# A new order of transfers and engine steps, and a projection whose last token tile is one part of 512 columns

### What does this kernel compute?

```python
xn = _layernorm(x, axis=-1)
# attention: 16 heads of 32, chunks of 128 tokens
qkv = xn @ w_qkv.T                       # split into q, k, v
q, k = _lrpe(q, theta), _lrpe(k, theta)  # concat(x*cos(theta*i), x*sin(theta*i))
# per chunk:
scores = einsum('bhid,bhjd->bhij', qi, ki) * diag_decay
o = scores @ vi + einsum('bhid,bhdv->bhiv', qi * q_decay, state)
state = block_decay * state + einsum('bhjd,bhjv->bhdv', ki * k_decay, vi)
s = y @ w_proj.T
# feed-forward, operands rounded to fp8 e4m3
g = silu(qdot(gelu(qdot(xn, w_gating[0])) * qdot(xn, w_gating[1]), w_linear))
out = x + s * g
```

### What was edited?

The x tiles are issued first, then the q weights, five gating pieces, and the k and v weights. The decay table follows load.8 and w_proj follows load.9; the linear pieces come after all gating pieces. The lists of TensorE, ScalarE, VectorE and GpSimd are reordered, and some steps change engines (scaling of pieces, high parts of weights, q times decay). The last token tile of the projection is one part of 512 columns in its own bank; it was one of 384 in the bank of the linear layer and one of 128.

```diff
--- before.py
+++ after.py
@@ -69,43 +69,43 @@
 ORDER = {
     "pe": """
         warm.0 warm.1 warm.2 xt.0 xt.1 warm.3 xt.2 xt.3 warm.4 ffn.0 spread.0 ffn.1 q.0 ffn.2 spread.1 q.1 ffn.3
-        k.0 spread.2 ffn.4 k.1 ffn.5 v.0 v.1 v.2 v.3 ffn.6 kt.0 k.2 score.0 ffn.7 k.3 ffn.8 kt.1 kv.0 ffn.9
-        score.1 kv.1 ffn.10 y.0 ffn.11 q.2 kt.2 ffn.12 kv.2 score.2 ffn.13 y.1 ffn.14 q.3 ffn.15 y.2 kt.3 lin.0
-        lin.1 score.3 kv.3 lin.2 most.0 most.1 most.2 y.3 lin.3 rest.0 rest.1 rest.2 most.3 rest.3
+        k.0 spread.2 ffn.4 k.1 ffn.5 v.0 ffn.6 v.1 v.2 v.3 k.2 kt.0 ffn.7 kv.0 score.0 ffn.8 k.3 kt.1 ffn.9
+        score.1 ffn.10 y.0 ffn.11 kv.1 q.2 kt.2 ffn.12 kv.2 score.2 ffn.13 y.1 ffn.14 q.3 kt.3 ffn.15 kv.3
+        score.3 y.2 lin.0 most.0 y.3 most.1 rest.0 rest.1 most.2 lin.1 lin.2 lin.3 rest.2 most.3 rest.3
     """,
     "act": """
-        angle.0 turn.0 angle.1 turn.1 scale.0 angle.2 angle.3 abs.0 table.0 xh.0 x8.0 x8.1 xh.1 x8.2 x8.3
-        scale.1 xh.2 xh.3 up.0 gate.0 gelu.0 gate.1 scale.2 up.1 w_high.1 w_high.2 scale.3 gate.2 scale.4 up.2
-        w_high.4 w_high.3 scale.5 w_high.6 up.3 gate.3 gelu.1 scale.7 gelu.2 gelu.3 turn.2 gate.4 up.4 scale.8
-        gelu.4 turn.3 w_high.7 gate.5 gelu.5 up.5 vtok.0 vtok.1 abs.1 table.1 vtok.2 vtok.3 abs.2 abs.3 up.6
-        k_tok.0 table.2 table.3 gate.6 gelu.6 up.7 gate.7 gelu.7 scale.100 up.8 gate.8 gelu.8 k_tok.1 scale.12
-        gate.9 up.9 gelu.9 gate.10 up.10 gelu.10 scale.104 yv.0 up.11 scale.106 scale.107 gate.11 gelu.11
-        k_tok.2 up.12 gate.12 gelu.12 gate.13 up.13 gelu.13 yv.1 up.14 gate.14 gelu.14 up.15 gate.15 gelu.15
-        yv.2 k_tok.3 ffnev.0 tanh.0 ffnev.1 tanh.1 ffnev.2 tanh.2 yv.3 ffnev.3 tanh.3
+        angle.0 turn.0 angle.1 angle.2 angle.3 turn.1 abs.0 table.0 x8.0 x8.1 xh.0 scale.0 x8.2 x8.3 xh.1 xh.2
+        xh.3 scale.2 up.0 gate.0 scale.3 w_high.1 gelu.0 up.1 gate.1 gelu.1 turn.2 turn.3 up.2 w_high.4 gate.2
+        gelu.2 scale.5 up.3 gate.3 gelu.3 scale.7 w_high.6 w_high.7 up.4 gate.4 gelu.4 w_high.10 w_high.11
+        scale.8 gate.5 gelu.5 up.5 vtok.0 scale.10 abs.1 up.6 table.1 abs.2 abs.3 vtok.1 vtok.2 table.2 vtok.3
+        table.3 gate.6 gelu.6 k_tok.0 up.7 scale.11 gate.7 gelu.7 gate.8 gelu.8 up.8 k_tok.1 up.9 gate.9 gelu.9
+        scale.101 w_high.3 gate.10 gelu.10 up.10 scale.14 yv.0 gate.11 gelu.11 up.11 scale.103 k_tok.2 gate.12
+        gelu.12 up.12 scale.104 gate.13 gelu.13 up.13 scale.107 yv.1 up.14 gate.14 gelu.14 k_tok.3 up.15 gate.15
+        gelu.15 yv.2 ffnev.0 tanh.0 yv.3 ffnev.1 tanh.1 ffnev.2 tanh.2 ffnev.3 tanh.3
     """,
     "dve": """
-        bn.0 reduce.0 clamp.0 bn.1 aggr.0 bn.2 round.0 norm.0 bn.3 norm.1 aggr.1 top.0 norm.2 norm.3 xl.0 top.1
-        xl.1 pair.0 diag.0 round.1 xl.2 xl.3 w_scale.0 w_scale.1 w_scale.2 w_high.0 w_low.0 top.2 top.3 round.2
-        pair.1 diag.1 rotq.0 w_low.1 w_low.2 round.3 w_scale.3 w_scale.4 w_scale.5 w_scale.6 w_scale.7 top.4
-        w_high.5 w_low.4 top.5 pair.2 diag.2 w_low.5 round.4 round.5 rotk.0 w_scale.8 w_scale.9 w_scale.10
-        w_high.8 w_high.9 w_high.10 w_low.8 w_high.11 w_low.9 w_low.10 w_low.11 w_scale.11 old_back.0 scale.9
-        w_low.3 w_low.6 w_low.7 reduce.1 reduce.2 reduce.3 clamp.1 v_dec.0 v_dec.1 clamp.2 clamp.3 scale.6
-        round.6 round.7 rotk.1 v_dec.2 scale.10 round.8 round.9 round.10 rotq.1 mul.0 mul.1 mul.2 rotk.2 cast.0
-        cast.1 cast.2 mul.3 cast.3 act.0 act.1 scale.11 act.2 act.3 st.0 rotk.3 scale.101 round.11 mul.4 cast.4
-        act.4 state.0 mul.5 mul.6 scale.13 mul.7 scale.102 mul.8 state.1 mul.9 cast.5 act.5 cast.6 act.6 cast.7
-        cast.8 act.7 act.8 scale.103 mul.10 round.12 round.13 round.100 st.1 round.101 round.102 round.103
-        round.104 cast.9 cast.10 act.9 rotq.2 scale.14 mul.11 cast.11 act.10 act.11 state.2 scale.15 mul.12
-        cast.12 act.12 scale.105 round.105 round.106 round.107 round.14 round.15 mul.13 cast.13 act.13 qdec.2
-        st.2 mul.14 cast.14 rotq.3 act.14 mul.15 cast.15 act.15 gated.0 gated.1 st.3 state.3 gated.2 out.0 out.1
-        out.2 gated.3 out.3
+        bn.0 reduce.0 bn.1 clamp.0 aggr.0 bn.2 bn.3 norm.0 norm.1 aggr.1 top.0 norm.2 norm.3 top.1 pair.0
+        round.0 diag.0 xl.0 scale.1 round.1 xl.1 xl.2 w_scale.0 xl.3 w_scale.1 w_scale.2 w_high.0 w_low.0
+        w_low.1 round.2 top.2 top.3 pair.1 diag.1 rotq.0 w_scale.3 w_scale.4 w_scale.5 w_scale.6 scale.4 round.3
+        round.4 w_low.4 w_scale.7 top.4 top.5 round.5 pair.2 diag.2 w_high.5 w_low.5 rotk.0 w_scale.8 w_low.6
+        w_scale.9 w_scale.10 w_scale.11 old_back.0 w_high.8 w_high.9 w_low.8 w_low.9 w_low.10 w_low.11 w_low.7
+        scale.9 scale.6 round.6 round.7 round.8 round.9 reduce.1 v_dec.0 clamp.1 reduce.2 clamp.2 round.10
+        reduce.3 clamp.3 rotk.1 rotq.1 v_dec.1 v_dec.2 mul.0 mul.1 mul.2 mul.3 mul.4 mul.5 cast.0 cast.1 rotk.2
+        mul.6 act.0 act.1 cast.2 act.2 state.0 cast.3 round.11 cast.4 cast.5 act.3 act.4 mul.7 cast.6 act.5
+        act.6 st.0 scale.12 mul.8 rotk.3 scale.100 round.12 cast.7 scale.13 act.7 round.13 cast.8 act.8 mul.9
+        cast.9 act.9 w_high.2 w_low.2 w_low.3 scale.102 mul.10 cast.10 act.10 round.14 st.1 state.1 mul.11
+        qdec.1 scale.15 round.15 rotq.2 round.100 round.101 round.102 state.2 round.103 mul.12 cast.11 act.11
+        cast.12 act.12 round.104 scale.105 round.105 scale.106 mul.13 cast.13 round.106 st.2 round.107 act.13
+        mul.14 cast.14 rotq.3 act.14 state.3 mul.15 cast.15 act.15 qdec.3 st.3 gated.0 out.0 gated.1 out.1
+        gated.2 out.2 gated.3 out.3
     """,
     "pool": """
-        rstd.0 rstd.1 qdec.0 qdec.1 qdec.3
+        rstd.0 rstd.1 qdec.0 qdec.2
     """,
     "sp": """
-        xload.0 load.0 xload.1 xload.2 xload.3 w.0 w.1 load.1 w.2 w.3 w.4 load.2 w.5 load.3 load.4 small.0
-        load.5 load.6 load.7 load.8 load.9 load.10 load.11 load.12 load.13 decay.0 load.100 load.101 w_proj.0
-        load.102 load.103 load.104 load.105 load.106 load.107 load.14 load.15 store.0 store.1 store.2 store.3
+        xload.0 xload.1 xload.2 xload.3 w.0 w.1 load.0 load.1 load.2 load.3 load.4 w.2 w.3 w.4 w.5 small.0
+        load.5 load.6 load.7 load.8 decay.0 load.9 w_proj.0 load.10 load.11 load.12 load.13 load.14 load.15
+        load.100 load.101 load.102 load.103 load.104 load.105 load.106 load.107 store.0 store.1 store.2 store.3
     """,
 }
 
@@ -254,10 +254,7 @@
 
         def columns_out(n):
 
-            if n < C - 1:
-                return [(slice(0, DIM), s_ps[:, n, :])]
-            cut = 3 * DIM // 4
-            return [(slice(0, cut), job_ps[:, 0:cut]), (slice(cut, DIM), s_ps[:, n, 0:DIM - cut])]
+            return [(slice(0, DIM), s_ps[:, n, :])]
 
         def half_of(n):
 
@@ -301,9 +298,9 @@
                     sp.dma_start(wpT[:, :, :].rearrange("p k n -> p (k n)"), w_proj).then_inc(wp_in, 16)
                 if kind == "store":
                     for cols, _ in columns_out(n):
-                        sp.wait_ge(res_ready, n + 1 + (n == C - 1 and cols.stop == DIM))
+                        sp.wait_ge(res_ready, n + 1)
                         sp.dma_start(out[0, n * P:(n + 1) * P, cols], res[:, n, cols]).then_inc(stored, 16)
-            sp.wait_ge(stored, 16 * (C + 1))
+            sp.wait_ge(stored, 16 * C)
 
 
         @block.gpsimd
@@ -612,7 +609,7 @@
                 if kind == "out":
                     dve.wait_ge(g2_ready, n + 1)
                     for cols, bank_part in columns_out(n):
-                        part = n + (n == C - 1 and cols.stop == DIM)
+                        part = n
                         dve.wait_ge(proj_done, part + 1)
                         nc.vector.scalar_tensor_tensor(res[:, n, cols], bank_part, 0.5, g2[:, n, cols], ALU.mult, ALU.mult
                                                        ).then_inc(out_used, 1)
@@ -787,8 +784,6 @@
                         pe.wait_ge(wp_in, 16)
                         pe.wait_ge(st_ready, G)
                         pe.wait_ge(y_ready, G - 1)
-                    if kind == "most" and n == C - 1:
-                        pe.wait_ge(ffn_ready, C)
                     if kind == "rest" and n == 0:
                         pe.wait_ge(y_ready, G)
                     for cols, bank_part in columns_out(n):
```

### What does the profiler show before the change?

How to read it: one execution, slowest core, us unless ns; L and a number is a source line. 1 busy time by engine, 2 the same in 40 slices (tenths; PEclk the granted TensorE clock), 3 DMA queues, 4 the chain that set the end, 5 groups by cost and what they waited for, 6 DMA issues and landing times.

```text
span 143.8 us, 2999 instructions; the slowest of 8 cores (135.9 to 143.8 us)
## 1 busy us (share of the span) xinstructions
PE 127.6 (89%) x1228; PEld 66.9 (47%) x1228; DVE 96.3 (67%) x199; ACT 80.3 (56%) x125; POOL 8.1 (6%) x12
## 2 busy tenths in 40 slices
PE   6947968899999999996959299999999999999990
PEld 2415633444434455544625035764474564445460
DVE  0299897999999999849949914998620183000394
ACT  4599996899993699738707156445262303001300
POOL 2012000050000000000000500000031000000000
PEclk9995999999999999999999959999999999999999
DMA  4999999999100019999399920000000000000043
GB/s 88 233 322 303 280 211 408 316 303 329 80 0 0 0 58 284 323 325 351 126 284 284 369 91 5 5 0 0 5 0 5 0 0 5 0 0 5 0 157 135
DMA packets 6205, 20.45 MB, mean 142 GB/s; under 512 B 688, under 2 KB 1072, under 8 KB 5936
## 3 DMA queue, kind: packets, MB, share of 16 engines
q1 hardware_dynamic: 6048, 20.20, 44.7%
q10 hardware_dynamic: 144, 0.07, 0.4%
HBM read 19.21 MB, written 1.05 MB: 141 GB/s over the span
## 4 chain that ended last, share of the span: by engine, by line
PE 47%; DMA 20%; DVE 19%; issue 7%; SPq 5%; ACT 1%; DVEq 0%
DMA ring<-in_w_gating 12%; DMA decay<-in_decay 8%; PE s_ps L796 8%; DVE wl L489 5%; PE job_ps L782 5%; PE up_ps L702 5%; PE gate_ps L702 5%; PE job_ps L675 4%; PE y_ps L757 4%; PE s_ps L725 4%; PE y_ps L749 3%; PE up_ps L782 2%; PE gate_ps L782 2%; SPq L297 2%; PE job_ps L796 2%
## 5 line engine op out<-in xcount | busy, mean ns | idle before, releaser
L702 PE MATMUL up_ps<-x,wg 128*128 128x512 fp8e4 x64 | 17.0, 387 | 3.0 <-issue 3.0
L702 PE MATMUL gate_ps<-x,wg 128*128 128x512 fp8e4 (+1 forms) x68 | 16.5, 367 | 2.0 <-ACT gate L419 1.3
L419 ACT ACTIVATE act<-up_ps 128x512 bf16<-128x512 f32 x16 | 9.5, 594 | 10.6 <-PE up_ps L702 10.6
L419 ACT ACTIVATE gate<-gate_ps 128x512 bf16<-128x512 f32 x16 | 9.5, 592 | 5.9 <-PE gate_ps L702 5.9
L796 PE MATMUL s_ps<-wpT,yT 128*128 128x512 f32 (+1 forms) x32 | 11.8, 513 | 0.0
L702 PEld LDWEIGHTS up_ps<-x,wg 128*128 128x128 f16 x64 | 6.2, 98 | 10.6 <-issue 3.5
L617 DVE SCALAR_TENSOR_TENSOR xn<-s_ps,trig 128x512 f32<-128x512 f32 (+1 forms) x4 | 2.3, 586 | 13.0 <-PE s_ps L796 13.0
L330 POOL TENSOR_TENSOR q_dec<-q_rot,dec 128x768 f32<-128x768 f32 x3 | 5.6, 1878 | 89.0 <-PE y_ps L757 73.6
L354 ACT ACTIVATE wg<-ring 128x1024 f16<-128x1024 f32 x9 | 9.5, 1055 | 2.0 <-DMA ring<-in_w_gating 2.0
L581 DVE TENSOR_TENSOR st<-s_ps,decay 128x2048 f32<-128x2048 f32 x4 | 9.2, 2288 | 1.9 <-DMA decay<-in_decay 1.8
L387 ACT ACTIVATE gate<-gate 128x512 bf16<-128x512 bf16 x16 | 9.9, 627 | 0.2
(11 more groups left out here) (104 smaller groups left out, 253.9 us busy)
## 6 DMA issues: line engine op xcount, KB each, us to landing
ring<-in_w_gating SPq DMA_DIRECT2D x16, 512.0 KB, 8.5
ring<-in_w_linear SPq DMA_DIRECT2D x8, 512.0 KB, 8.9
wl<-in_w_qkv SPq DMA_DIRECT2D x4, 512.0 KB, 11.8
xin<-in_x SPq DMA_DIRECT2D x4, 256.0 KB, 7.1
yT<-in_w_qkv SPq DMA_DIRECT2D x2, 512.0 KB, 16.9
decay<-in_decay SPq DMA_DIRECT2D x1, 1024.0 KB, 11.4
wpT<-in_w_proj SPq DMA_DIRECT2D x1, 1024.0 KB, 14.5
out<-xn SPq DMA_DIRECT2D x3, 256.0 KB, 2.0
```

What stands on the lines that cost most here:

```text
L419: nc.scalar.activation(slot, ps[:, :], ACT.Copy, scale=1.0 / F8).then_inc(ready, 1)
L702: ins = nc.tensor.matmul(ps[:, c * CH:(c + size) * CH], wg8[:, n % W8_RING, i, kb, :], x8[:, c:c + size, kb, :], start=kb == 0, stop=kb == ...
```

### What were the times without the change?

| | before |
|---|---|
| time, median of 3 runs | 145.93 us (144.81 to 146.78) |
| time of the profiled execution | 145.62 us |
| its span, slowest core / all cores | 143.8 us / 135.9 to 143.8 us |
| TensorE busy | 127.6 us, 89% |
| VectorE busy | 96.3 us, 67% |
| ScalarE busy | 80.3 us, 56% |
| moved by DMA | 20.45 MB, mean 142 GB/s |
| instruction queues | 13 packets, 0.18 MB |

### What was expected?

TensorE was taken to bound the kernel from about 25 us on, 89% busy. The sum was 145.93 + 0.5 (front) - 1 (decay) - 5 (stops and low clock) = 140.4 us, range 136.5 to 144.0.

### Did it help?

Faster: a run takes 3.9% less time than it did.

| | before | after |
|---|---|---|
| time, median | 145.87 us (144.81 to 146.78, 4 runs) | 139.87 us (139.64 to 139.99, 4 runs) |
| ratio, 95% interval | 1 | 0.961 (0.956 to 0.966) |
| profiled execution, its time | 145.62 us | 139.64 us |
| its span, slowest core / all cores | 143.8 / 135.9 to 143.8 us | 137.9 / 134.6 to 137.9 us |
| TensorE busy (slowest core) | 127.6 us, 89% | 125.5 us, 91% |

The kernel is 3.9% faster.

A forecast was written before the change was run, and what follows sets the result against it.

The forecast's parts named there:

- The main cause: Whole kernel: TensorE bounds it from about 25 us on, 89% busy; order helps only where it stands still or runs slow.
- The reading of the stops: Middle of matmul groups: stops of 1.81 and 3.01 us, read as instruction fetches behind the weight traffic.
- The size of the middle: Stretch with the decay wait and larger stops: at most 1 us from decay, 5 us counted on from the rest.
- 5 of 6.7 us of stops and low clock: Middle: two stops, about 1.9 us lost at low clock and thinner later loads; four items 6.7 us, 5 counted on.
- 1 us for the decay table: Middle: decay no longer lands last at 63.5 us; this returns at most 1 us.
- The first masked scores: Middle: by the count of VectorE's list they still end near 66 us, limiting the decay return to 1 us.
- The later loads are spread more thinly with the two tables moved: Middle: decay and w_proj moved into the empty slices thin the later loads there; no separate size given.
- The front: Start up to the first q rotation: rotation near 27.3 us instead of 25.70 us; 0.5 us slower although x tiles come earlier.
- the landing near 25.5 us: Front: second half of the K weights, ending 5.5 MB deep in the queue, lands then at about 0.3 MB per us.
- The way to the other side: Near 25 us: TensorE waits for K weights, falls to low clock, fetch stops return elsewhere; 146.5 us, no own chance given.
- The end: Last projection tile: one part of 512 columns instead of 384 and 128, within 0.3 us.

### Why was the prediction right, and where a step of it was wrong?

The forecast was 140.4 us, from 145.93 us, by one argument: TensorE bounds the kernel, so the order pays only where TensorE stands still, and it stood still between 60 and 86 us behind a full DMA queue. Measured: 139.87 us, ratio 0.961 (0.956 to 0.966). The main cause of the gain is that TensorE lost most of its stops in that stretch, once the transfers no longer ran there without a break.

- **The main cause held.** Between 60 and 86 us TensorE was busy 22.1 us on the mean of the eight cores before and 25.9 us after, 3.8 of the 4.0 us by which the mean span fell; the DMA moved 225 to 271 GB/s there before and 118 to 162 GB/s after. Moving only the decay table and w_proj in the old kernel gave 142.24 us beside 146.32 us, ratio 0.981 (0.968 to 0.994): 4.1 of 6.0 us by the medians, half of the gain by the ratios, and half of those 3.8 us (24.0 us busy).
- **The reading of the stops held for the large ones.** They were taken for instruction fetches behind the weight traffic, because they fall in the middle of groups of matmuls. With eight more matmuls at the start of the old kernel both moved eight matmuls up the stream. Between the two stops lie 126 matmuls and as many weight loads, 252 instructions, and the one stop left in the changed kernel lies 125 matmuls ahead of the place of the first. The instruction queue's 0.16 MB came in 10 packets, and from 86 to 137 us core 7 of the old kernel moved nothing but six transfers of 16.4 KB, 4 to 11 us apart. The Trainium skill, "Runtime: NRT & Kernel Launch", section "Instruction fetch mechanics", says that engines fetch by their own DMA queue in blocks of 16 KiB, 256 instructions, and that the cost of crossing a boundary is mostly hidden. The spacing comes close to that; the cost was not hidden here, 1.81 and 3.01 us on the slowest core. That the stops shrank when two transfers left the stretch shows the part of the traffic. It is not all: the 0.78 us left in the changed kernel fall where its DMA moved nothing from 59 to 61 us, and with the tables early in the old kernel one core stood 0.36 us at the 715th matmul without any transfer beside it. What delays these small ones is open, and no row names a stop's fetch.
- **The size of the middle was set too low.** Counted on were 5 of 6.7 us of stops and low clock, and 1 us for the decay table. On the slowest cores 1.81 + 3.01 us fell to 0.78 us, the low clock with its 1.9 us went, and TensorE's waits of 1.14 and 0.29 us behind the decay table went too: 7.4 us. The first masked scores were expected to end near 66 us still, the reason for at most 1 us; they ended at 64.4 us, 65.8 us before, and no core waited for them. A new wait of 1.01 us for later masked scores took part of it back.
- **A second way in which the traffic stops TensorE was not seen.** An engine that scales weight pieces in the order of its list also empties the banks of TensorE; when a piece is late, the bank waits with it. Core 0 of the kernel before lost 2.58 us before the 13th feed-forward step (ffn.12) that way, and its next eight matmuls ran at the low clock (1.86 and 1.88 us for four, 1.04 and 1.03 us elsewhere). With the tables early and nothing else changed all eight cores stood there, 0.58 to 2.34 us; with two scalings also put behind the gate step no core did, and the time was 140.81 us.
- **"The later loads are spread more thinly with the two tables moved" was half of it.** The new lists thin them out as well: with the tables put back late in the changed kernel the time was 142.21 us, ratio 0.976 (0.968 to 0.984), and the unnamed stops above 1 us did not return. The two halves take away the same stops, and each alone leaves waits for late weight pieces. By the medians they overlap (4.1 and 4.1 us alone, 6.0 us together); by the ratios they nearly add up (1.9 and 2.4%, 3.9% together), so how far they overlap in time is not shown.
- **The front was mis-sized.** The first rotation of q was expected at 27.3 us, from K weights that land 5.5 MB deep at 0.3 MB per us, and the front 0.5 us slower. It came at 24.84 us on the slowest core, where VectorE waited for no transfer before it, and at a median of 25.4 us over the cores, 25.3 us before. By the traffic row the new queue had moved 5.7 MB at 20.7 us, the sum of the first six slices. The step that failed is the landing near 25.5 us: 5.5 MB at 0.3 MB per us are 18.3 us, so it leaves the queue 7.2 us without a byte, and the old kernel had already moved 1.2 MB by then. The V projection started at a median of 40.9 us over the cores, against 41.2 us before: 0.3 us faster, near nothing. The new front is still needed: with the old front of the queue under the new lists the kernel took 147.48 us in one execution, because ScalarE waits for the third gating piece with TensorE's banks full behind it.
- **The way to the other side did not come.** A low clock after a wait for the K weights near 25 us was to give 146.5 us. TensorE's granted clock was 0.93 to 1.00 over the first 25 us and 1.00 from 25 to 60 us on every core.
- **The end held.** The one part was to be worth at most 0.3 us. With the last tile in two parts again the time was 140.11 us, ratio 0.964 (0.946 to 0.983), not to be told from 139.87 us; the tail took 8.12 to 8.50 us on the cores in two parts and 8.35 to 8.47 us in one.

The two errors, 0.8 us in the front and 1.4 us less the new wait in the middle, go the same way and make 1.2 us, while the sum came out 0.5 us high; they are taken from the slowest core of one execution each, and the other 0.7 us are not assigned, so that the forecast lies so near is partly luck. Not settled is also the last 1%: 0.972 (0.963 to 0.982) with four entries moved in the old kernel against 0.961 (0.956 to 0.966) with all of them.

### What carries over to other kernels?

An idle time in the middle of a group of equal matmuls, with no releaser named, is a suspect for an instruction fetch, the more so while the DMA row is full. A few more instructions at the start test it, for the stop then moves with the count; the counts from the start to the stops on other cores and in other versions, which stood in fixed steps here, are a test that needs no run. Look for empty slices in the traffic row and put large transfers without dependencies into them, ahead of those that wait for a free slot. Where one engine both handles incoming weights and empties accumulators, put the emptying first in its list, and change such a list and the queue's order together.

### What did the runs show that was not expected?

The stops scatter widely over cores that run the same program: in one execution of the kernel before, the two together took 4.82 us on core 7 and nothing on core 6, and the second alone was 0.94 to 4.23 us over the cores in the run with eight more matmuls. An idle time of 0.15 to 0.93 us before the V projection, on seven cores of the changed kernel, has no named cause either; it lies behind the 156th matmul, not in the steps of the others, and what it is stays open.

In the front of the changed kernel one VectorE operation (the low part of a block of K weights) took 2.30 us, while GpSimd multiplied q by its decay. Both begin within 0.1 us of each other:

```profile
28.00 1.83 POOL L327 TENSOR_TENSOR q_dec<-q_rot,dec 128x768 f32<-128x768 f32 x1 [15.80 <-DMA dec<-in_dec]
28.08 2.30 DVE L486 SCALAR_TENSOR_TENSOR wl<-wl,wsc,wh 128x512 f16<-128x512 f32 x1
```

The same form took 0.74 to 0.75 us later in that front. Core 7 shows the same 2.30 us; on the other six cores the VectorE operation began 0.21 to 0.65 us ahead of GpSimd's and took 0.74 or 0.75 us. On the slowest core it lies in the chain that ended last. In the kernel before, a maximum over 1024 columns beside the same GpSimd operation kept its 1.21 us, so not every form is held up. Why was not tried.
